# Cross-attention and mixture-of-experts block: three pieces of the first batch's work put elsewhere

## The diff under test

In `first`, the four values' projections on TensorE stand behind the queries, and ScalarE copies them behind q_hi instead of ahead of the transposed x. VectorE takes the statistics of batches 1 to 3 ahead of the first logits, and their aggregation ahead of the last logits. Of the normalisation of batches 1 to 3, the four tiles of batch 3 go behind the second normalisation of batch 0. GpSimd's spreading of the next keys waits until the second normalisation of the batch before is done.

```diff
             def keys(a):
                 pool.wait_ge(mx_ready, 2 * NT * a + 1)
+                pool.wait_ge(xn2_ready, NT * a)
                 spread_keys(pool, kb_hi, k_hi, a).then_inc(kb_ready, 1)
                 spread_keys(pool, kb_lo, k_lo, a).then_inc(kb_ready, 1)
...
-                move_values()
                 move_xt(0)
                 q_upper(0)
+                move_values()
                 exps(0, 0)
...
                 q_lower(0)
+                dve.wait_ge(x_in, 16)
+                stats1_step(range(NT, B * NT))
                 logits(0, 0, None)
...
                 logits(0, 6, None)
+                ln1(range(NT, B * NT))
                 logits(0, 7, None)
-                dve.wait_ge(x_in, 16)
-                stats1_step(range(NT, B * NT))
-                ln1(range(NT, B * NT))
                 normalise(0, 0)
...
                 normalise(0, 1)
-                normalise1(1, range(NT, B * NT))
+                normalise1(1, range(NT, 3 * NT))
                 residual(0)
                 stats2_step(0)
                 ln2(0)
                 normalise2(0)
+                normalise1(1, range(3 * NT, B * NT))
                 x2_lower(0)
...
             pe.matmul(ps_t[:, 0:B * Z], wkv_sb[:, 0:D], ctx_sb[:, :], start=True, stop=True).then_inc(k_proj, 1)
-            for b in range(B):
-                last = pe.matmul(ps_v[0:Z, b * D:(b + 1) * D], ctx_sb[:, b * Z:(b + 1) * Z], wkv_sb[:, D:2 * D], start=True, stop=True)
-            last.then_inc(vp_ready, 1)
+
+            def project_values():
+                for b in range(B):
+                    last = pe.matmul(ps_v[0:Z, b * D:(b + 1) * D], ctx_sb[:, b * Z:(b + 1) * Z], wkv_sb[:, D:2 * D], start=True, stop=True)
+                last.then_inc(vp_ready, 1)
...
                 turn_x(0)
                 queries(0, None)
+                project_values()
                 logits(0, 0, None)
```

## The program it belongs to

```python
B, S, D, Z, HEADS, E, HID = 4, 512, 128, 77, 16, 8, 176
n   = layernorm(x)                                # per token
q   = n @ w_q + b_q
k,v = split(ctx @ w_kv + b_kv)
a   = softmax(q k^T - triu(ones(S, Z)) * 1e12)    # per head
x   = x + (a v) @ w_out + b_out
n   = layernorm(x)
rw  = top-2 of softmax(n @ gate_w^T) + gate_b, weighted by the softmax
h_e = silu((n @ w1_e + b1_e) * (n @ w3_e + b3_e))
x   = x + sum_e rw_e * (h_e @ w2_e + b2_e) + shared expert
```

## Baseline

| what | us |
|---|---|
| time, median of 3 runs (lowest, highest) | 293.93 (293.49, 296.26) |
| span of the profiled execution (its own time is not listed apart) | 290.8 |
| TensorE matmul busy, of the span | 252.3 (87%) |
| VectorE busy | 215.3 (74%) |
| ScalarE busy | 157.6 (54%) |
| GpSimd busy | 94.9 (33%) |
| first up projection of batch 0 starts | 60.35 |

### Profiler output for the unedited kernel

How to read it: one execution, slowest core, us unless ns; L and a number is a source line. 1 busy time by engine, 2 the same in 40 slices (tenths; PEclk the granted TensorE clock), 3 DMA queues, 4 the chain that set the end, 5 groups by cost and what they waited for, 6 DMA issues and landing times. The chain is left out here.

```text
span 290.8 us, 4479 instructions
## 1 busy us (share of the span) xinstructions
PE 252.3 (87%) x1334; PEld 194.6 (67%) x1334; DVE 215.3 (74%) x400; ACT 157.6 (54%) x276; POOL 94.9 (33%) x74
## 2 busy tenths in 40 slices
PE   2659873199999999879999999799999999989994
PEld 1549873076689887547698886466799885656670
DVE  5697678649978647799978558899878286949753
ACT  2314940045566657645666557464666668546771
POOL 5840482700111126720321126801111136013551
PEclk9876997569999999999999999999999999999999
DMA  6900100101000000000000000000000000000000
GB/s 200 395 3 2 9 5 5 37 1 39 0 3 0 0 2 1 0 36 36 0 0 0 0 0 0 0 36 0 0 0 0 0 0 0 36 5 0 0 0 36
DMA packets 8500, 6.46 MB, mean 22 GB/s; under 512 B 5837, under 2 KB 6680, under 8 KB 8488
## 3 DMA queue, kind: packets, MB, share of 16 engines
q1 hardware_dynamic: 8488, 6.32, 7.0%
HBM read 4.32 MB, written 1.05 MB: 18 GB/s over the span
## 5 line engine op out<-in xcount | busy, mean ns | idle before, releaser
L327 POOL TENSOR_TENSOR h_lo<-h_sb,h_hi 128x512 fp32r<-128x512 f32 x20 | 25.8, 1289 | 89.0 <-ACT h_hi L472 89.0
L320 POOL TENSOR_TENSOR tr_work<-rb_sb,up_work 128x512 f32<-128x512 f32 x20 | 25.7, 1287 | 74.6 <-ACT rb_sb L459 67.9
L734 DVE SCALAR_TENSOR_TENSOR up_work<-ps_v,vec,up_work 128x512 f32<-128x512 f32 x52 | 38.9, 747 | 13.5 <-PE ps_v L884 10.7
L757 DVE SCALAR_TENSOR_TENSOR h_sb<-tr_work 128x512 f32<-128x512 f32 x44 | 38.6, 877 | 8.0 <-POOL tr_work L320 5.9
L450 ACT ACTIVATE up_work<-ps_u,vec 128x512 f32<-128x512 f32 x52 | 35.4, 681 | 16.5 <-PE ps_u L884 16.4
L415 ACT ACTIVATE lg<-lg 128x616 f32<-128x616 f32 x32 | 23.0, 718 | 32.7 <-DVE lg L626 32.5
L968 PE MATMUL ps_m<-vw,pt 128*128 (+2 forms) x320 | 38.3, 275 | 2.2 <-DVE ao L635 1.5
L464 ACT ACTIVATE tr_work<-up_work 128x512 f32<-128x512 f32 x52 | 32.7, 629 | 13.6 <-DVE up_work L734 13.4
L968 PEld LDWEIGHTS ps_m<-vw,pt 128*128 128x128 f32 x320 | 37.5, 192 | 2.6 <-ACT pt L422 2.6
L1023 PE MATMUL ps_rby<-h_sb,w_sb 128*128 128x512 f32 x64 | 33.1, 602 | 5.4 <-DVE h_sb L757 5.4
L422 ACT ACTIVATE pt<-ps_t 128x512 f32<-128x512 f32 (+1 forms) x40 | 21.1, 528 | 11.2 <-PE ps_t L949 10.9
(11 more groups left out here) (141 smaller groups left out, 504.8 us busy)
## 6 DMA issues: line engine op xcount, KB each, us to landing
out<-y_sb SPq DMA_DIRECT2D x4, 256.0 KB, 2.0
up_work<-w SPq DMA_DIRECT2D x1, 792.0 KB
tr_work<-w SPq DMA_DIRECT2D x1, 792.0 KB
x_all<-x SPq DMA_DIRECT2D x1, 768.0 KB, 5.0
w_sb<-w SPq DMA_DIRECT2D x1, 768.0 KB
xn<-x_all SPq DMA_DIRECT2D x3, 256.0 KB, 2.4
x_all<-x SPq DMA_DIRECT2D x1, 256.0 KB, 2.9
cst<-consts SPq DMA_DIRECT2D x1, 222.5 KB, 3.3
```

The costliest lines, as they stand in the source:

```text
L320: pool.tensor_tensor(pr_sb[n % 2][:, :], rb_sb[:, :], p_sb[n % 2][:, :], ALU.mult).then_inc(pr_aided, 1)
L327: pool.tensor_tensor(h_lo[n % 3][:, :], h_sb[h_slot(n)][:, :], h_hi[n % 3][:, :].bitcast(f32), ALU.subtract).then_inc(h_lo_ready, 1)
L734: dve.scalar_tensor_tensor(p_sb[n % 2][:, :], ps_v[:, :], vec[:, V_B3 + c:V_B3 + c + 1], u_sb[n % 2][:, :], ALU.add, ALU.mult).then_inc(p_ ...
L757: dve.scalar_tensor_tensor(h_sb[h_slot(n)][:, :], t_sb[n % 2][:, :], 1.0, src[:, :], ALU.add, ALU.mult).then_inc(h_ready, 1)
```

## A guess before measuring

One chain through TensorE was taken to bound the first 64 us. About +1.9 us to the residual and -1.6 us after it summed to about +0.3 us; leaning higher for the clock, it gave 294.7 us, range 291.8 to 297.4.

## On the chip

The edit cost 1.6% of the run time.

The changed kernel takes 299.69 us (median of 4 runs, 297.77 to 300.27), the kernel before 294.05 us beside it: ratio 1.0165, 95% interval 1.0112 to 1.0217, so slower by 1.1 to 2.2%. The profiled execution, the slowest of the four, took 300.27 us, with a span of 298.4 us against 290.8; since executions of the kernel before with a span near 290.8 us are among its fastest (292.63 us in a later group), the two traces lie further apart (7.6 us) than the medians (5.6 us).

What follows compares the result with a forecast made beforehand.

Steps and rivals of the forecast that it cites:

- the 25 small transfers: Before the first weighing at 30.12: the 25th issue at about 28.2 lands near 30 and ends the wait, not the probabilities.
- Their slip: At the placement of the values and the first weighing: both come 3.5 us later, with the values copied near 12.4 to 13.0.
- the net cost to the residual: From the values' placement to the residual: about +1.9 us, later placement less the 1.46 us wait of the second pair of weighings.
- The low clock behind the gap: At the first weighings: TensorE idles some 4 us before, and a low clock through them would add about 3 us.
- the way to the other side, The strongest case for a slower kernel: Through the weighings: a low clock adds about 3 us, giving 297.5 us; slower by over 1% had chance 0.26.
- The gain from the earlier statistics: Ahead of the first average on VectorE: statistics leave that stretch, so the second pair of weighings no longer waits 1.46 us.
- The saving at the second normalisation: Batch 0's second normalisation, no longer beside GpSimd's key spreads: from 4.98 us towards 1.11 us, saving 3.9 us.
- the part given back by the last batch's tiles beside the key spreads: Before the lower half of x2: four tiles held beside the spreads take back about 2.3 us, leaving -1.6.
- The sum at the first up projection: At the first up projection, 60.35 before: cost to the residual and remaining saving together give about +0.3 us.

## Looking back

### Why the prediction was wrong

The kernel was forecast at 294.7 us (291.8 to 297.4), about as before, and took 299.69. The main cause: the values reach the matrix that the first weighing reads by 25 small transfers, this placement was already the last thing that the first weighing waited for, and the move made it 4.4 us later. The copy of the values started at 13.19 instead of 8.79 us, the first weighing at 34.51 instead of 30.12, and TensorE's low clock behind the gap made it 6.5 us by the next logits. Holding back the transfers alone, in the kernel before, gave a ratio of 1.023 (1.016 to 1.030) against 1.0165 (1.011 to 1.022) for the whole change. With the values' projection and copy alone put back to their old place, the changed kernel's first up projection came 4.49 of the 5.12 us sooner.

Point by point:

- That the 25 small transfers, and not the probabilities named as releaser, end the wait for the first weighing was right: it needs the first tile's probabilities alone, which were there at 26.70 (the releaser named at 30.12 is the copy of the second tile's), and with only the transfers held until 13.88, the weighing came at 34.59.
- Their slip was put at 3.5 us, with the copy of the values about when q_hi ends (12.4 to 13.0), and measured 4.4. The values' own projection stands on TensorE between the queries and that copy: the queries' projection ended near 11.4 us, about as before, the values' took 1.92 us from 11.24 on, and the copy could start only at 13.19.
- The step that failed is the net cost to the residual, put at +1.9 us (3.5 of slip, less 1.46 for a wait that the earlier statistics take away, which would make 2.04): it measured +6.58 (48.47 to 55.05). In its place the traces show 4.39 of slip; 2.37 more for the low clock, until the second weighing (6.76 late); 1.54 won by the earlier statistics, until the third (5.22 late); and 1.39 lost again to a collision, until the second average (6.61 late).
- The low clock behind the gap was left out of the likeliest case and kept as the way to the other side; it made the weighing take 4.62 instead of 2.47 us, while with five idle matmuls in the gap the weighing took 2.47 again at the same start. The rows that should have decided this were there: in the kernel before, TensorE idled 2.4 us from 16.3, and its clock then stood at 0.50, which is 1.2 GHz, from 20 to 26 us (the stretch, its length, TensorE's busy time and so on; the last three columns are clock, DMA share, GB/s):

```profile
16.30:18.70 2.40, 0.00 (x0) 0.00 (x0) 2.37 (x3) 0.00 (x1) 1.71 (x1) 1.00 0.04 2
20.00:26.00 6.00, 4.96 (x22) 4.88 (x22) 4.60 (x7) 2.70 (x5) 0.00 (x0) 0.50 0.04 2
```

- The gain from the earlier statistics came and was given back at once. With the statistics earlier, VectorE reached its cast of w2 0.1 us after GpSimd had begun to split w3, and the cast took 4.55 instead of 1.02 us, so that the second average was 6.61 us late again. This collision was not foreseen. The Trainium skill, "SBUF — State Buffer", section "Who interferes with whom", says that a VectorE instruction in a two-port mode, which a cast can enter, contends with GpSimd for a shared pair of ports: whichever issues first has the pair for its whole instruction, and the other is blocked. The trace agrees: the cast ended 0.9 us after GpSimd's instruction of 3.77 us; in which mode the cast ran, no trace shows.
- The saving at the second normalisation was right: 3.9 us foreseen, 3.86 measured (4.98 to 1.12). So was the part given back by the last batch's tiles beside the key spreads: 2.3 foreseen, 2.38 measured, and 2.37 in the changed kernel with those tiles alone put back ahead of the residual.
- The sum at the first up projection was put at +0.3 us and measured +5.12. The strongest case for a slower kernel, 297.5 us by 3 us more for a low clock through the weighings, had the right mechanism and was still 2.2 us short; being slower by over 1% had a chance of 0.26.
- The loop behind it was taken as unchanged. From the first up projection to the last copy of y it took 229.91 us against 227.41, because the clock fell at two of its seams, where one iteration ends and the next begins. The windows of the changed kernel and of the one with the gap filled, at the seams (columns as above):

```profile
132.00:136.00 4.00, 4.00 (x13) 2.86 (x12) 2.32 (x8) 2.51 (x4) 0.00 (x0) 0.62 0.18 66
196.00:200.00 4.00, 3.96 (x11) 2.71 (x12) 3.04 (x10) 2.18 (x5) 0.00 (x0) 0.57 0.14 52
```

```profile
132.00:136.00 4.00, 3.91 (x15) 2.47 (x14) 3.66 (x8) 3.26 (x6) 0.00 (x0) 1.00 0.35 131
196.00:200.00 4.00, 3.91 (x17) 2.44 (x16) 3.66 (x8) 2.69 (x5) 0.00 (x0) 1.00 0.17 66
```

In the eight traces the loop took 227.4 and 227.8 us with no such fall, 228.5 to 228.9 with one, 229.7 and 229.9 with two: some 1.1 us for each. Both traces of the changed kernel have two, but the clock was not the same in all of its eight executions: the four with a mean granted clock of 0.937 took 299.62 to 300.27 us, the four with 0.948 took 297.34 to 297.88. GpSimd's new wait ahead of the keys is not what lengthens the loop: the kernel with the gap filled has it too, and its loop took 227.84 us. Whether the change brings the falls about, by shifting the loop, or whether they fell so by chance, stays open.

### What to carry to other kernels

Where the profile names a releaser that had long been done, look for the transfer behind it, and count its issues from the first to the last: work that feeds a long row of small transfers can be on the critical path even when its result seems to be needed much later, as the copy of the values was here, 21 us ahead of the weighing. A gap on TensorE is priced with the clock behind it, when the same trace shows the clock falling after a shorter one. And before VectorE's work is moved earlier or later, look at which GpSimd instruction it will start beside: two of the other moves won time here, and lost all or much of it again that way.

### What the runs showed of the hardware that was not expected

Starting 0.1 us behind another engine's instruction cost 3.5 us: VectorE's cast took 1.02 us in the three traces in which it began 1.7 us ahead of GpSimd's subtraction, and 4.54 to 4.57 us in the five in which it began 0.1 us behind it. A gap of 5.4 us on TensorE halved its clock for the 4.5 us that followed (0.50 from 34.5 to 39.0 us), and matmuls that nobody needs, put into that gap, brought the kernel's ratio to the kernel before to 1.0022, from 1.0165 and 1.0144 in two other groups of runs; about 1.75 us of that shows ahead of the loop, and the rest at the loop's seams, where that execution's clock did not fall.
